# A graph network kernel: two neighbour sweeps in one program, the edge gates one step ahead, and stored indicator strips

**Profile.** The page is one execution under the profiler, slowest core; times in us unless marked ns, Lnnn a source line. Parts: engine busy times, 40 slices in busy tenths (PEclk is TensorE's granted clock), DMA queues, the critical chain, the costliest instruction groups (busy, mean ns, idle before and its releaser), DMA issues. The chain is left out here.

```text
span 5994.3 us, 148242 instructions
## 1 busy us (share of the span) xinstructions
PE 4534.2 (76%) x58935; PEld 3127.9 (52%) x58935; DVE 3681.7 (61%) x4093; ACT 2143.0 (36%) x5695; POOL 3127.3 (52%) x2864
## 2 busy tenths in 40 slices
PE   1555776877498987988975888858898989767664
PEld 0444665666344453444435887754445445466664
DVE  5777998988611127666658999970011002299997
ACT  0222224888400007888875777740000000100000
POOL 0000002888575727777725887836371736067775
PEclk9666998999798978999997998979997999689998
DMA  5887665877498948888853555529895989366664
GB/s 146 256 254 228 222 227 216 314 309 307 174 368 301 356 165 320 329 327 317 325 197 150 208 207 205 210 86 339 302 363 203 369 301 360 110 212 233 230 230 140
DMA packets 526191, 1516.51 MB, mean 253 GB/s; under 512 B 70918, under 2 KB 382281, under 8 KB 459209
## 3 DMA queue, kind: packets, MB, share of 16 engines
q1 hardware_dynamic: 433226, 1355.76, 62.7%
q0 software_dynamic: 65856, 102.87, 5.1%
q10 hardware_dynamic: 26656, 51.39, 2.3%
HBM read 1084.81 MB, written 425.00 MB: 252 GB/s over the span
## 5 line engine op out<-in xcount | busy, mean ns | idle before, releaser
L211 POOL DMA_INDIRECT gate_b<-mv_rows,mv_idx x1568 | 1769.2, 1128 | 518.1 <-issue 480.4
L3150 POOL TENSOR_TENSOR g_msg<-g_msg 128x455 f32<-128x455 f32 x343 | 543.5, 1595 | 169.5 <-DVE g_msg L2992 169.5
L3117 ACT ACTIVATE g_msg<-g_psg,g_expw 128x64 f32<-128x64 f32 x2401 | 532.8, 363 | 163.7 <-PE g_psg L3063 159.1
L3395 POOL TENSOR_TENSOR q_msg<-q_msg 128x448 f32<-128x448 f32 x343 | 487.0, 1429 | 161.2 <-DVE q_msg L3306 161.2
L1575 DVE COPY high<-ps_h 128x512 f32<-128x512 f32 x42 | 29.0, 691 | 865.3 <-PE ps_l L1526 865.3
L1521 PE MATMUL ps_h<-ring,h 128*128 128x512 bf16 (+1 forms) x2058 | 432.1, 363 | 105.1 <-DMA ring<-adjT_s 83.0
L1562 ACT COPY low<-ps_l 128x448 f32<-128x448 f32 x42 | 22.3, 532 | 1364.4 <-PE ps_l L1526 1364.4
L1521 PE MATMUL ps_h<-ring,other 128*128 128x512 bf16 (+1 forms) x2058 | 431.8, 363 | 68.0 <-DMA ring<-adjT_s 46.7
L841 POOL IOTA f_spare_i<- 128x8 int32 x1 | 0.1, 134 | 915.3 <-POOLq L106 915.3
L196 POOL DMA_DIRECT2D mv_rows<-gate_d x196 | 111.9, 571 | 533.7 <-issue 440.0
L1521 PEld LDWEIGHTS ps_h<-ring,h 128*128 128x128 bf16 x2058 | 194.0, 100 | 326.5 <-issue 144.3
(11 more groups left out here) (396 smaller groups left out, 10669.8 us busy)
## 6 DMA issues: line engine op xcount, KB each, us to landing
ring<-adjT_s SPq DMA_DIRECT2D x196, 1568.0 KB, 9.5
ring<-adj_s SPq DMA_DIRECT2D x98, 1568.0 KB, 9.0
adj_s<-m_strip SPq DMA_DIRECT2D x49, 1568.0 KB
adjT_s<-m_strip SPq DMA_DIRECT2D x49, 1568.0 KB
g_rows<-src_hot SPq DMA_DIRECT2D x49, 1568.0 KB, 10.9
g_rowd<-dloc_d SPq DMA_DIRECT2D x49, 1568.0 KB, 6.7
q_rows<-src_hot SPq DMA_DIRECT2D x49, 1568.0 KB, 6.6
q_gates<-gate_b SPq DMA_DIRECT2D x343, 224.0 KB, 3.2
```

What stands on the lines that cost most here:

```text
L211: nc.gpsimd.indirect_dma_start(gate_b, bass.IndirectOffsetOnAxis(ap=mv_idx[:, b, k:k + 1], axis=0), mv_rows[:, b, k * D:(k + 1) * D], None ...
L3117: nc.scalar.activation(msg[:, b, 0, k * C1:k * C1 + D], ps_g[:, b, k * D:(k + 1) * D], ACT.Copy, scale=expw[:, J % 2, n:n + 1])
L3150: nc.gpsimd.tensor_tensor(msg[:, b, 2, :], msg[:, b, 1, :], upper(b, 1), ALU.subtract).then_inc(last, 1)
L3395: nc.gpsimd.tensor_tensor(msg[:, b, 2, :], msg[:, b, 1, :], upper(b, 1), ALU.subtract).then_inc(last, 1)
```

**Timings so far.**

| | before |
|---|---|
| median of three runs | 5998.64 us (5997.0 to 6001.39) |
| the profiled execution's own time | 5995.88 us |
| span of that execution | 5994.3 us |
| TensorE busy (matmul) | 4534.2 us, 76% |
| VectorE busy | 3681.7 us, 61% |
| GpSimd busy | 3127.3 us, 52% |
| ScalarE busy | 2143.0 us, 36% |
| DMA, mean rate | 253 GB/s |
| last message part of layer 3, GpSimd (line 3395) | 343 instructions, mean 1429 ns |
| ring loads of the sweeps | 294 of 1568 KB, 9.0 to 9.5 us from issue to landing |
| layer 3 loads: indicator rows, gates | 49 of 1568 KB, 6.6 us; 343 of 224 KB, 3.2 us |

**Task.**

```python
# layer 0 (twice) and layer 2 (two directions, twice): neighbour sums
agg = jax.ops.segment_sum(h[src], dst, num_segments=n) * norm[:, None]
y   = agg @ W + b
# layer 1: attention over the incoming edges of each node
weights = jnp.exp(logits - seg_max[dst]); weights = weights / segment_sum(weights, dst)[dst]
out = segment_sum(weights * edges, dst)
# layer 3: a gate for each edge from a two-layer network, then gated sums
gate = leaky_relu(edge_attr @ W1e + b1e, 0.1) @ W2e + b2e
y    = segment_sum(gate * x_n[src], dst)
```

**Patch.** Three things change.

1. `gate_hidden` and `gate_scale` of the next gate are issued one step earlier, in the rank and the sort stages; the rank product of a step moves to that step's end.
2. Two sweeps form one program. The ring's loads go on from one sweep to the next, the closing product of the first sweep is formed inside the second, and where the second sweep reads what the first wrote (layer 0), TensorE waits on `ready` for each of seven pieces. Gate moves of both follow one another.
3. In the attention sums, the last 10 of the 25 groups of `hot` (128 x 2560 bf16, 655 KB a block) are stored to memory, and in layer 3 they are loaded into `hot` instead of formed; VectorE forms 15 groups in one instruction instead of 12 and 13 in two.

```diff
 # rank stage, TensorE
-                        for m in range(2):
-                            n = i * 4 + (2 * b + m)
-                            gate_hidden(pe, gates, n, m, i * 32 + (16 * b + 16), first and b == 0)
-                        if not (first and b == 0):
-                            rank(i if b else i - 1, 1 - b, fresh and not (b and not first))
                         for m in range(2):
                             gate_out(pe, gates, i * 4 + (2 * b + m), m, first and b == m == 0)
+                            if not (last and b == 1):
+                                gate_hidden(pe, gates, i * 4 + (2 * b + m + 2), m, i * 32 + (16 * b + 32), False)
+                        rank(i, b, first)
...
 # sort stage, TensorE
-                        if with_gates:
-                            gate_hidden(pe, gates, i * 2 + b, b, i * 16 + 16, first)
+                        if with_gates and not (last and b == 1):
+                            gate_hidden(pe, gates, i * 2 + (b + 1), 1 - b, i * 16 + (16 + 16 * b), first and b == 0)
                         sort(i, b, first)
...
 # sweeps, TensorE
-                    def turn(i, bank):
-
-                        for kb in range(NBLK):
-                            swept(i, kb, bank)
-                            if kb == 1 and not (isinstance(i, int) and i == 0):
-                                product(i - 1)
-                    alternating(pe, turn)
-                    product(NBLK - 1)
+                    def program(m):
+                        def turn(i, bank):
+                            fresh = isinstance(i, int) and i == 0
+                            for kb in range(NBLK):
+                                if m == 1 and fresh and follows:
+                                    pe.wait_ge(ready, kb + 1)
+                                swept(m, i, kb, bank)
+                                if kb == 1 and not (m == 0 and fresh):
+                                    product(*((m - 1, NBLK - 1) if fresh else (m, i - 1)))
+                        alternating(pe, m, turn)
+                    program(0)
+                    program(1)
+                    product(1, NBLK - 1)
...
 # attention sums, SyncE
                             row_s(i, J + 1)
+                            hot_kept(i, J + 1)
...
+                    def hot_kept(i, J):
+                        sp.wait_ge(hots, number(i, J, 1) * 2)
+                        sp.nop(nofuse=True)
+                        line = dst_hot[bass.ds(number(i, J), 1)].rearrange("a p f -> p (a f)")
+                        sp.dma_start(line, hot[J % 3][:, KEPT:NT2 // GP].rearrange("p g v k -> p (g v k)")) \
+                            .then_inc(hot_out[J % 3], 16)
...
 # layer 3, SyncE
+                            if u == 5 and not final:
+                                if J > 0:
+                                    sp.wait_ge(scat, chunk(i, J))
+                                strip(i, J + 1)
...
 # layer 3, VectorE
                                 if u == 2:
-                                    spread(i, J + 1, slice(0, 12), J == 0)
-                                if u == 4:
-                                    spread(i, J + 1, slice(12, NT2 // GP), J == 0)
+                                    spread(i, J + 1, slice(0, KEPT), J == 0)
...
 # layer 3, TensorE, before the first scatter of a block
-                            pe.wait_ge(hots, i * 8 + (2 * J + 2))
+                            pe.wait_ge(hots, i * 4 + (J + 1))
+                            pe.wait_ge(hots_in[J % 2], i * 32 + (16 * (J // 2) + 16))
```

More of the change, by code:

```diff
@@ L142, in build_program @@
     src_hot = dram("src_hot", (NT, P, NT * P), BF16)
+    KEPT = 15
+    dst_hot = dram("dst_hot", (NT, P, (NT2 // GP - KEPT) * P * GP), BF16)
     xt_d = dram("xt_d", (NP, D), F32)
@@ L612, in rank, with turn @@
                     mm.then_inc(ranked, 1)
-                def turn(i, first, fresh):
+                def turn(i, first, last):
                     for b in range(2):
                         for m in range(2):
-                            n = i * 4 + (2 * b + m)
-                            gate_hidden(pe, gates, n, m, i * 32 + (16 * b + 16), first and b == 0)
-                        if not (first and b == 0):
-                            rank(i if b else i - 1, 1 - b, fresh and not (b and not first))
-                        for m in range(2):
-                            gate_out(pe, gates, i * 4 + (2 * b + m), m, first and b == m == 0)
-                turn(0, True, True)
-                turn(1, False, True)
-                with pe.Fori(2, NCH // 2) as i:
+                            gate_out(pe, gates, i * 4 + (2 * b + m), m, first and b == m == 0)
+                            if not (last and b == 1):
+                                gate_hidden(pe, gates, i * 4 + (2 * b + m + 2), m, i * 32 + (16 * b + 32), False)
+                        rank(i, b, first)
+                for m in range(2):
+                    gate_hidden(pe, gates, m, m, 16, True)
+                turn(0, True, False)
+                with pe.Fori(1, NCH // 2 - 1) as i:
                     turn(i, False, False)
-                rank(NCH // 2 - 1, 1, False)
+                turn(NCH // 2 - 1, False, True)
             @block.scalar
@@ L636, in take, with turn @@
                     copy.then_inc(taken, 1)
-                def turn(i, first, seconds):
+                def turn(i, first, last, seconds):
                     for b in range(2):
[L640 to L643, removed]
                         for m in range(2):
@@ L646, in turn @@
                             gate_store(act, gates, n, m, n, i * 32 + 16 * b, first and b == 0)
[L647 to L651, removed]
+                            if not (last and b == 1):
+                                gate_scale(act, gates, i * 4 + (2 * b + m + 2), m, False)
+                        take(i, b, seconds[b])
+                for m in range(2):
+                    gate_scale(act, gates, m, m, True)
+                turn(0, True, False, (False, False))
+                turn(1, False, False, (False, True))
+                with act.Fori(2, NCH // 2 - 1) as i:
+                    turn(i, False, False, (True, True))
+                turn(NCH // 2 - 1, False, True, (True, True))
                 for b in range(2):
@@ L744, in sort, with turn @@
                     mm.then_inc(sorted_s, 1)
-                def turn(i, first, with_gates=True):
+                def turn(i, first, with_gates=True, last=False):
                     for b in range(2):
-                        if with_gates:
-                            gate_hidden(pe, gates, i * 2 + b, b, i * 16 + 16, first)
+                        if with_gates and not (last and b == 1):
+                            gate_hidden(pe, gates, i * 2 + (b + 1), 1 - b, i * 16 + (16 + 16 * b), first and b == 0)
                         sort(i, b, first)
@@ L752, in turn @@
                             gate_out(pe, gates, i * 2 + b, b, first and b == 0)
+                gate_hidden(pe, gates, 0, 0, 16, True)
                 turn(0, True)
-                with pe.Fori(1, PAIRS) as i:
+                with pe.Fori(1, PAIRS - 1) as i:
                     turn(i, False)
+                turn(PAIRS - 1, False, last=True)
                 for i in range(PAIRS, NT // 2):
@@ L765, in take, with turn @@
                                    ps_s[:, b, 0:2 * NT].rearrange("p (a k) -> p a k", a=2)).then_inc(taken, 1)
-                def turn(i, first, with_gates=True):
+                def turn(i, first, with_gates=True, last=False):
                     for b in range(2):
-                        if with_gates:
-                            gate_scale(act, gates, i * 2 + b, b, first)
+                        if with_gates and not (last and b == 1):
+                            gate_scale(act, gates, i * 2 + (b + 1), 1 - b, first and b == 0)
                         take(i, b)
@@ L773, in turn @@
                             gate_store(act, gates, i * 2 + b, b, i * 2 + (SG_RANK + b), i * 16, first)
+                gate_scale(act, gates, 0, 0, True)
                 turn(0, True)
-                with act.Fori(1, PAIRS) as i:
+                with act.Fori(1, PAIRS - 1) as i:
                     turn(i, False)
+                turn(PAIRS - 1, False, last=True)
                 for i in range(PAIRS, NT // 2):
@@ L1272, in build_program, with __init__, sweep_pair @@
     sweeps = [0]
-    def sweep(in_edges, weight, scale, accumulate, tail=None):
-        n = sweeps[0]
-        sweeps[0] += 1
+    class Job:
+        def __init__(self, in_edges, weight, scale, accumulate, tail=None):
+            self.in_edges, self.weight, self.scale, self.accumulate, self.tail = in_edges, weight, scale, accumulate, tail
+    def sweep_pair(*jobs):
+        n0 = sweeps[0]
+        sweeps[0] += 2
         def program(short):
             if short:
-                sweep_short(n, in_edges, weight, scale, accumulate, tail)
```

(137 more changed lines are left out.)

43 lines of the change are left out of this document (15 added, 28 removed).

**Effect.** The edit saved 3.5% of the run time.

The changed kernel took 5794.04 us (5788.19 to 5798.92, three runs) against 5998.64 us: a ratio of 0.9651, 95% interval 0.963 to 0.9672. The profiled executions have spans of 5994.3 and 5792.3 us, 202.0 us apart. The table cuts both spans at the same instructions (from the first to the last instruction of the named kind, or from one stage's last to the next one's first).

What follows compares the result with a forecast made beforehand. Leaders were VectorE in rank and sort, TensorE in sweeps, VectorE with GpSimd close behind in block sums. Gains of 60 + 25 + 60 + 60 - 5 = 200 us gave 5800 us, range 5735 to 5880.

Steps and rivals of the forecast that it cites:

- VectorE's wait in the rank and sort stages: Rank: VectorE idles about 3.6 us in each of 26 steps, 91 us removable; sort: some 0.7 us in 46 steps.
- the cap by DMA: Rank stage: DMA share already 0.88 at 252 GB/s, so the gain stops at about two thirds, 60 us of 91.
- a stage left out of the sum: Attention logits: the prediction's sum has no term for them; the results table lists 0 us as predicted.
- Sort stage: Sort stage: VectorE some 0.7 us idle in each of 46 steps with gates; 25 of 33 us taken back.
- Sweeps: Pairs of sweeps: three boundaries where TensorE waits for the first ring load go away, 60 us gained.
- the ring keep up: Sweeps: with TensorE over 90% busy away from the boundaries, ring loads arrive in time; no cost charged.
- Layer 3: Layer 3's sums: ten groups' comparison saves 1.4 us in each of 49 blocks, 70 us, cut to 60 for GpSimd leading.
- Attention sums: Attention sums: VectorE 98% busy and 655 KB more stored in each block; a charge of 5 us.
- The strongest way to end slower: Attention sums: store delays indicator rows some 3 us in 49 blocks, rank gains nothing, layer-3 strips late: 6065 us; slower: 0.03.

**Why the prediction came out, and where it did not hold.**

The main cause of the measured outcome is VectorE's wait in the rank and sort stages. The kernel before made VectorE stand about 3.5 us in each of 26 rank steps (88.7 us in the 25 waits behind the first) for a gate that TensorE and ScalarE formed in the same step; with the gates' first layer formed one step ahead the rank stage went from 475.2 to 390.9 us and the sort stage from 375.8 to 346.2 us, 114 of the 202 us. With that part alone the kernel took 5900.3 us, 98 less. The prediction had this wait as the cause and priced it at 91 us in the rank stage, before it cut that.

The step that failed is the cap by DMA. The prediction took the rank stage's DMA share of 0.88 at 252 GB/s as near its end and cut 91 us to 60. The stage then ran at 316 GB/s, with a share printed as 1.03 and VectorE 97% busy, and gained 84 us. So a share near 1 was no ceiling here. The trace of the kernel before already spoke against the cap, in its first two sweeps and in one stretch of them (the last two numbers are DMA share and GB/s):

```profile
1650.00:2190.00 540.00, 490.94 (x3332) 249.11 (x3332) 96.25 (x189) 8.91 (x21) 338.87 (x392) 0.93 0.91 330
1700.00:1750.00 50.00, 49.83 (x344) 25.64 (x342) 12.10 (x22) 0.53 (x1) 36.46 (x42) 0.97 1.02 369
```

The share adds up the time of all packets over 16 engines, so packets that overlap count twice, and it can pass 1.

The second miss was a stage left out of the sum. The attention logits, of which no line changed, took 866.5 instead of 837.0 us. The cause is where the loop's code stands: in each of six turns TensorE stood 4.4 to 5.2 us for its next page of instructions, 12 products behind the loop's start, and a fetch of 16.4 KB began 2.3 to 2.4 us before it went on each time. In the 12 us from the start of a turn its granted clock was 0.57 in five of the six, against 0.86 to 1.00 before. This is shown from both sides: 64 instructions more ahead of the stage and 192 behind it, in branches never taken, brought the changed kernel's stage to 831.2 us and the kernel from 5794.0 to 5770.3 us, and 100 ahead and 156 behind brought the same break into the kernel before and took it from 5998.1 to 6032.1 us. The two misses nearly cancel, and that is luck: the total of 5800 against 5794.0 us is better than its parts. The page "Runtime: NRT & Kernel Launch" of the Trainium skill, section "Instruction fetch mechanics", states that instructions come in blocks of 16 KiB and that a taken branch out of the blocks at hand forces a fetch; the trace agrees, with packets of 16.4 KB and some 3 us of wait at the loop's start. The second wait, at the page behind it, is what these runs measured, 3.4 to 5.4 us.

The other steps held in the main. Sort stage: 25 us were predicted from 0.7 us of idle VectorE in each of 46 steps, and 29.6 measured; its wait for the gate was 26.4 us in all, in every second step (23 waits). Sweeps: 60 us were predicted for three boundaries without a gap; 17.9 came at the first boundary and 36.9 at the two later ones, 55 in all, since TensorE no longer waited the 21.1, 15.9 and 16.0 us for a first ring load; some waits for the ring moved behind the boundary (one of 3.6 us), where the prediction had the ring keep up. Layer 3, ten groups of the 0/1 matrix loaded instead of compared: 60 predicted, 55.9 measured; with that part alone 56.0, and the kernel took 5943.6 us. The comparisons fell by 70.9 us, 1.4 us a block as priced, and VectorE's remainders of the messages took 16 us of that back. Attention sums, where these groups are stored: a charge of 5 us, nothing measured; the stores fit beside the loads (214 to 257 GB/s, VectorE 98% busy in both). The strongest way to end slower, a store that delays the indicator rows, didn't happen.

The parts do not add: the earlier gates, the paired sweeps and the stored groups gained 98, 37 and 54 us alone, 189 together, and the whole gained 205. Both the gates alone and the pairs alone lost 26 to 30 us in the logits, the first on TensorE, the second on ScalarE, while the whole lost them once. With the logits left out the parts make some 244 us and the whole 234; where these 10 us lie wasn't found, and unchanged stages vary by up to 7 us from profile to profile.

**What to carry to other kernels.**

An idle time with one releaser that repeats in every step (here 3.6 us of 18.5) was worth nearly all of itself once the producer ran a step ahead; do not cut it for a DMA share below 1 when another stage of the same trace moves more bytes a second at the same share or above 1. After any change, compare the stages that it didn't touch: a long loop whose start stands just ahead of the end of a page of code (16.4 KB here) paid once per turn, and it shows as a wait for "issue" in the middle of a group of equal instructions. Before a change of under 1% is judged, that wait has to be looked for in both kernels, or a good change can be thrown away, and a bad one kept, for 30 us of code placement.

**What the runs showed of the hardware that I had not expected.**

Fetching instructions cost 3.4 to 5.4 us (18 waits in three kernels) where a page ended 12 or 13 products behind a loop's start, and in one turn of the kernel before 1.65 us where a break came behind 62 products; moved further, it cost nothing. Two fetches in a row began 6.0 to 6.8 us apart, and TensorE went on 2.2 to 2.4 us after the second began. Each such pause also cost clock: in the changed kernel 0.57 of full speed in the 12 us from a turn's start (0.72 in one turn), against 0.86 to 1.00 in the kernel before. The waits were as long on ScalarE (4 us) as on TensorE, and each engine's place was its own: the earlier gates alone brought TensorE's wait, the paired sweeps alone ScalarE's. Instructions that were never executed changed the kernel's time by -0.4% in one kernel and +0.6% in the other. The printed DMA share passed 1 (1.03 at 316 GB/s in the rank stage, 1.02 at 369 GB/s in a sweep).
